# The scan's mix in 64 moving columns: two units per product, half as many products, with the choice of halves on VectorE and the skip term on ScalarE

## The chip, the cores and the metric

The kernel runs on one core of one Trainium2 chip. The metric is the device time of one execution in microseconds (us). The core has five engines with a queue of instructions each: TensorE (PE for its matmuls, PEld for its weight loads), VectorE (DVE), ScalarE (ACT), GpSimd (POOL) and SyncE (SP, which issues the DMAs). An instruction may wait for semaphores that other engines count up.

## The reference

Four layers follow each other, each a mixing layer and a mixture of experts. The change touches only the third mixing layer, a Mamba-2 block whose scan works in chunks of 32 positions, with two heads of eight channels:

```python
def _ssd(x, A, Bm, Cm, chunk):          # x: dt * xs, chunk = 32, NH = 2 heads of HEADDIM = 8
    ...
    L = jnp.where(mask, jnp.exp(jnp.where(mask, seg, 0.0)), 0.0)
    Yd = jnp.einsum('bcln,bcsn,bhcls,bcshp->bclhp', Cc, Bc, L, xc)
    states = jnp.einsum('bcln,bhcl,bclhp->bchpn', Bc, decay_states, xc)
    ...
    Yo = jnp.einsum('bcln,bchpn,bhcl->bclhp', Cc, prev, jnp.exp(ac))
    return (Yd + Yo).reshape(b, l, h, p)
...
    y = _ssd(xs * dt[..., None], dt * A, Bm, Cm, CHUNK)
    y = y + xs * D[None, None, :, None]
    y = y.reshape(b, l, DIN) * jax.nn.silu(z)
```

Yd is what the kernel calls the mix: within a chunk, each position collects the positions before it, weighted by (C·B) times the decay L. `xs * D` is the skip term.

## The kernel before

The scan is the function `mamba_scan`. It goes over 8 images of 1024 positions in 64 steps of 128 positions (`STEPS = B * NB`, `NB = 8`). On the 128 partitions lie 4 quads of 32 rows; a quad holds two of the eight channel groups, and each group has two heads, so a quad has four units (`UNITS4 = 4`: two groups s by two heads h). A step has four chunks of 32 positions.

For step t, TensorE makes the exponents of L (`segment`, one matmul, L2178), the products C·B (`gram`, 16 matmuls of 32x32 weights and 64 moving columns, L2184), the chunk states (`states`, 16 of 32 columns, L2191), and then, for step t-2, the part from the carried state (`past`, 16 of 32 columns, L2197) and the mix (`mix`, 64 of 32 columns, L2204: four chunks by four units by four quads). ScalarE exponentiates L (L2076), takes half of the states (L2083), and copies C in two masked halves and B for step t+2 (`expand`, L2068 and L2070). VectorE folds in the other half of the states (L2118, L2123), scans them (L2131), transposes B and x for step t+2 (L2109), finishes step t-2 (`total`: the past part times its growth, L2152, and the mix plus the skip term, L2156), and makes M, L times C·B (`keep`, L2140). GpSimd scales the transposed x (`early` L1985, `weigh` L1994), masks the states (L2008), copies C (L2003) and gates the output of step t-3 (L2028, L2031). SyncE loads the data of image b+2 while b is computed (segments L1727 and L1731, x, B and C L1711, growth L1720, z L1714).

The order on each engine is written out by hand, with counting semaphores between the engines. TensorE's steps stand in a hardware loop over `i` whose body has two steps, inside a loop over `pair`, two images each. A step of TensorE begins when `keep` and the copy of C of two steps before are done:

```python
for k in range(2):
    t = pair * (2 * NB) + i * 2 + k
    pe.wait_ge(c_kept.sem, c_kept.at(t - 1))
    pe.wait_ge(c_kept_c.sem, c_kept_c.at(t - 1))
    segment(k, i * (2 * P) + k * P); gram(k); states(k); past(k); mix(k)
```

So TensorE may be up to two steps ahead of VectorE. `total` and `keep` on VectorE wait in turn for the mix of the same step (`c_mixed`). The scan stands from about 806 to 1036 us of the profiled execution; its last steps, `past` and `mix` for steps 62 and 63, come after the loop.

## Time and profile before

| what | us |
|---|---|
| median of 3 runs (lowest to highest) | 1711.57 (1709.26 to 1713.65) |
| the profiled execution, its own time | 1713.68 |
| its span, first to last instruction | 1711.9 |
| TensorE's loop of the scan, first segment to the end of step 63 | 806.5 to 1028.3 |
| two steps of that loop at the full clock, undisturbed | 6.03 to 6.08 |

The profile shows each instruction's start and duration on its engine. Busy times of TensorE overlap, since matmuls are pipelined; the distance from start to start of groups tells what a group costs. In the trace one fp32 matmul of the program is two matmul and two weight-load records, so `mix` shows 128 matmuls a step and `gram` 32. "issue" in the column of releasers is idle time for which no other engine is found.

### The profile page before, as it was taken

Reading aid. Unit: us, or ns where it says so; the run is one execution under the profiler, and the core shown is the slowest. Engines: PE = TensorE matmul, PEld = TensorE weight load, DVE = VectorE, ACT = ScalarE, POOL = GpSimd, SP = SyncE. Lnnn points to the kernel's source line nnn. Section 1 sums busy time; section 2 is a strip of 40 time slices with the busy share of each in tenths; the row PEclk is TensorE's granted clock in tenths of the full one; section 3 lists DMA queues with packets and bytes.
Section 4 is the critical chain, followed back from the end, with each engine's and each line's share of the span. In section 5 each row is a group of like instructions: output and inputs, shape, how many; then the busy total and the mean of one; then the engine's idle time right before and its main releaser. Section 6 shows DMA issues by size and latency. Waiting matters only on the chain.

```text
span 1711.9 us, 50067 instructions
## 1 busy us (share of the span) xinstructions
PE 1584.2 (93%) x21004; PEld 711.5 (42%) x21004; DVE 927.4 (54%) x2159; ACT 875.3 (51%) x1198; POOL 510.8 (30%) x685
## 2 busy tenths in 40 slices
PE   6889999999999899898888887899999887999998
PEld 3543333334333333343777773333333422333332
DVE  3675545346765575610566674755543478455542
ACT  3335555565556455553445456455555610556564
POOL 0002232320000456501566672122232253223223
PEclk8999999999999999999899999999999998999999
DMA  6004242310001765177234331233242271422522
GB/s 270 25 2 100 53 98 51 73 52 25 1 1 38 174 156 131 35 263 275 81 105 145 92 135 63 50 71 80 51 92 59 29 66 16 86 60 64 105 57 69
DMA packets 99705, 145.46 MB, mean 85 GB/s; under 512 B 52024, under 2 KB 66488, under 8 KB 98448
## 3 DMA queue, kind: packets, MB, share of 16 engines
q1 hardware_dynamic: 99600, 144.13, 33.6%
q8 instruction: 57, 0.93, 0.2%
q14 instruction: 48, 0.39, 0.1%
HBM read 106.08 MB, written 25.44 MB: 77 GB/s over the span
## 4 chain that ended last, share of the span: by engine, by line
PE 43%; DVE 3%; issue 3%; POOL 2%; ACT 1%; DMA 1%; SPq 0%; DVEq 0%; POOLq 0%; ACTq 0%
PE PS L1031 13%; PE PS L1008 13%; PE PS L2204 5%; PE PS L2184 2%; PE PS L2178 1%; PE PS L2197 1%; PE PS L2191 1%; PE PS L2482 1%; PE PS L973 1%; POOL ARENA L2644 1%; PE PS L2498 1%; DVE ARENA L2607 1%; PE PS L390 1%; PE PS L981 1%; PE PS L400 0%
## 5 line engine op out<-in xcount | busy, mean ns | idle before, releaser
L1092 ACT ACTIVATE ARENA<-PS,W 128x1024 f32<-128x1024 f32 x384 | 408.8, 1111 | 313.7 <-PE PS L1031 214.9
L947 POOL TENSOR_TENSOR ARENA<-ARENA 128x512 f32<-128x512 f32 x168 | 213.4, 1270 | 674.3 <-DVE ARENA L1204 674.2
L1008 PE MATMUL PS<-ARENA,W 64*128 64x512 f32 x1536 | 359.8, 607 | 4.9 <-DVE ARENA L1123 2.4
L1031 PE MATMUL PS<-ARENA,W 128*64 128x512 f32 x1536 | 351.1, 599 | 2.6 <-DVE ARENA L1204 2.6
L1204 DVE SCALAR_TENSOR_TENSOR ARENA<-PS,W,ARENA 128x512 f32<-128x512 f32 x192 | 144.1, 751 | 324.2 <-PE PS L1031 289.5
L1008 PEld LDWEIGHTS PS<-ARENA,W 64*128 64x128 f32 x1536 | 140.2, 186 | 169.6 <-issue 102.5
L1031 PEld LDWEIGHTS PS<-ARENA,W 128*64 128x64 f32 x1536 | 101.9, 137 | 241.1 <-issue 232.8
L663 POOL TENSOR_TENSOR ARENA<-ARENA 128x512 f32<-128x512 f32 x56 | 73.8, 1318 | 249.4 <-DVE ARENA L795 246.7
L2204 PE MATMUL PS<-ARENA 32*32 32x32 f32 x8448 | 104.8, 198 | 5.5 <-issue 5.2
L2204 PEld LDWEIGHTS PS<-ARENA 32*32 32x32 f32 x8448 | 94.2, 107 | 9.1 <-issue 6.4
L749 ACT ACTIVATE ARENA<-PS,W 128x1024 f32<-128x1024 f32 x64 | 67.9, 1110 | 46.0 <-PE PS L683 45.9
L2076 ACT ACTIVATE ARENA<-PS 128x512 f32<-128x512 f32 x64 | 38.2, 597 | 91.5 <-PE PS L2178 91.5
L795 DVE SCALAR_TENSOR_TENSOR ARENA<-PS,W,ARENA 128x512 f32<-128x512 f32 x64 | 47.8, 750 | 52.4 <-PE PS L694 43.5
L683 PE MATMUL PS<-ARENA,W 64*128 64x512 f32 x256 | 64.9, 621 | 4.9 <-ACT ARENA L749 4.3
L1832 PE MATMUL PS<-XN,ARENA 64*128 64x512 f32 (+2 forms) x288 | 64.8, 605 | 4.3 <-DVE ARENA L1878 2.7
L694 PE MATMUL PS<-ARENA,W 128*64 128x512 f32 x256 | 63.9, 605 | 4.6 <-DVE ARENA L795 4.6
L2482 PE MATMUL PS<-ARENA,W 64*64 64x512 f32 x288 | 55.1, 670 | 12.1 <-DVE ARENA L2607 11.1
L1551 PE MATMUL PS<-ARENA 64*128 64x512 f32 x256 | 64.0, 614 | 0.1
L2109 DVE STREAM_TRANSPOSE ARENA<-ARENA 128x256 f32<-128x256 f32 x64 | 26.7, 418 | 67.4 <-PEq L2677 67.4
L1562 PE MATMUL PS<-ARENA 128*64 128x512 f32 x256 | 62.6, 605 | 0.4 <-ACT ARENA L1613 0.3
L1609 ACT ACTIVATE ARENA<-PS 128x1024 f32<-128x1024 f32 x32 | 32.8, 1025 | 58.2 <-PE PS L1551 58.1
L1650 DVE TENSOR_SCALAR ARENA<-PS 128x1024 f32<-128x1024 f32 x32 | 39.2, 1225 | 35.2 <-PE PS L1551 34.8
(243 smaller groups left out, 2212.0 us busy)
## 6 DMA issues: line engine op xcount, KB each, us to landing
ARENA<-scratch_g SPq DMA_DIRECT2D x48, 768.0 KB, 11.9
ARENA<-scratch_g SPq DMA_DIRECT2D x80, 256.0 KB, 5.4
ARENA<-scratch_g SPq DMA_DIRECT2D x16, 512.0 KB, 8.3
W<-w_dram SPq DMA_DIRECT2D x1, 7299.5 KB, 21.1
ARENA<-XN SPq DMA_DIRECT2D x12, 512.0 KB, 3.0
ARENA<-XN SPq DMA_DIRECT2D x24, 256.0 KB, 7.1
scratch_x<-ARENA SPq DMA_DIRECT2D x8, 512.0 KB, 4.4
scratch_b<-ARENA SPq DMA_DIRECT2D x8, 512.0 KB, 3.6
```

The lines of the kernel that those rows point to most:

```text
L663: nc.gpsimd.tensor_tensor(SUM[:, t % 2, :], SUM[:, t % 2, :], TMP[:, e % 2, :], ALU.add)\
L683: last = mm(PS[:, (b % 2) * R + r, :], w(layer + "_w1", b * 128, (b + 1) * 128, half(r)), XS[half(r), k, :], start=True, stop=True)
L749: f(H[:, b, :], PS[:, (b % 2) * R:(b % 2) * R + R, :].rearrange("p a b -> p (a b)"), ACT.Gelu, bias=w(layer + "_b1", b, b + 1)).then_inc(e ...
L947: nc.gpsimd.tensor_tensor(SUM[:, k, :], SUM[:, k, :], TMP[:, e % 2, :], ALU.add)\
L1008: last = mm(PS[:, (u % UPS) * R + r, :], w(layer + "_w1", b * 128, (b + 1) * 128, half(r)), XS[half(r), t % 2, :], start=True, stop=True)
L1031: last = mm(PS[half(r), out_of(e), :], w(layer + "_w2", b * C, (b + 1) * C), H[:, u % HS, r * T:(r + 1) * T], start=part == 0, stop=part = ...
L1092: f(H[:, u % HS, :], PS[:, at:at + R, :].rearrange("p a b -> p (a b)"), ACT.Gelu, bias=w(layer + "_b1", b, b + 1)).then_inc(e_gelu.sem, 1)
L1204: v.scalar_tensor_tensor(by_group(TMP[:, e % 2, :] if e else SUM[:, k, :]), by_group(PS[:, out_of(e), :]), w(layer + "_b2", e, e + 1), WB[ ...
L1551: last = mm(PS[:, 2 * r + h, :], XH[half(r), k, m * TOK:(m + 1) * TOK], XH[half(r), k, h * T:(h + 1) * T], start=True, stop=True)
L1832: last = mm(PS[:, 4 * (u % 2) + 2 * r + h, skip:], wt, XN[half(r), q * S + h * T + skip - back:q * S + (h + 1) * T - back], start=tap == T ...
L2204: last = mm(PS[g, MIXED + k, P + j * CHUNK:P + (j + 1) * CHUNK], XD[g, k, j, u * CHUNK:(u + 1) * CHUNK], M[g, k, u * P + j * CHUNK:u * P + ...
L2482: last = mm(PS[half(r ^ x), kern_bank(m, i, x), :], w("i_ws", at, at + C, half(r)), RR[half(r), q * S + h * T:q * S + (h + 1) * T], start= ...
```

## The change

A product of the mix now takes one head of both groups at once: its weights are the 32x32 block of x of one head (for both groups, in the group's own columns), and its moving operand is the 64 columns of M of that head for both groups. There are four chunks by two heads by four quads, 32 products of 64 columns a step instead of 64 of 32. Each row of the result then has two candidates, of which one belongs to its group. VectorE picks with the 0/1 mask `m_own` in two steps: candidate 0 times mask plus the skip term, then candidate 1 times the other mask plus that. The skip term x·D, which VectorE had folded into its one addition, is now made ahead by ScalarE (`skip`, into `XK`). GpSimd's `weigh` writes x in the new arrangement. Two semaphores of an earlier stage are counted on (`s_relu` as `c_lifted` for the skip term, `s_clip` as `c_begun` for VectorE's first step).

```diff
@@ -335,6 +335,14 @@
             c.base = CREDIT
         loaded.base += 16
 
+        def behind_similarity(done, n):
+            late = Count(done.sem)
+            late.base = done.base + n
+            return late
+
+        c_lifted = behind_similarity(s_relu, Q * JS)
+        c_begun = behind_similarity(s_clip, Q * JS)
+
         def within(block):
 
             return nc.Block() if block is None else nullcontext(block)
@@ -1923,7 +1931,8 @@
             OUT = a.take(2, S)
             L, M = a.take(2, T), a.take(2, T)
             BS, CS, XS, YD = (a.take(2, P) for _ in range(4))
-            XD = a.take(2, SQ4, UNITS4 * (CHUNK + HD))
+            XD = a.take(2, NH * (P + HD))
+            XK = a.take(2, P)
             CE = a.take(2, 2, P)
             SX = a.take(2, SQ4, 2 * DIN)
             DECAY = a.take(2, NB * DIN, SQ4 + 1)
@@ -1934,10 +1943,17 @@
             DTT = ROWS[:, 0:S].rearrange("p (j b u) -> p j b u", j=NCH, b=B)
             DDT = ROWS[:, S:2 * S].rearrange("p (j b u) -> p j b u", j=NCH, b=B)
             SEG, GRAM, OWN, MIXED = 0, 2, 4, 6
-            PAST, MIX = slice(0, P), slice(P, 2 * P)
+            PAST, MIX = slice(0, P), [slice((1 + s2) * P, (2 + s2) * P) for s2 in range(2)]
 
             def pieces(v):
                 return v.rearrange("p (j u q) -> p j u q", u=UNITS4, q=HD)
+
+            def by_head(v):
+                return v.rearrange("p (j s h q) -> p j s h q", s=2, h=NH, q=HD)
+
+            def places(v):
+                v = v.rearrange("p (h c) -> p h c", h=NH)[:, :, 0:P]
+                return v.rearrange("p h (j s c) -> p j s h c", s=2, c=DIN)[:, :, :, :, 0:HD]
 
             def cells(v):
                 return v.rearrange("p (c j) -> p c j", j=SQ4 + 1)
@@ -1990,10 +2006,10 @@
                         b, k, now = whole(t)
                         n = t % NB
                         pool.wait_ge(c_mixed.sem, c_mixed.at(t + 1))
-                        places = XD[:, t % 2].rearrange("p j (u c) -> p j u c", c=CHUNK + HD)
-                        nc.gpsimd.tensor_tensor(places[:, :, :, 0:HD], pieces(XT[:, n, :]),
-                                                DTT[:, n * SQ4:(n + 1) * SQ4, b, :].unsqueeze(3)
-                                                .to_broadcast([P, SQ4, UNITS4, HD]), ALU.mult).then_inc(c_xd.sem, 1)
+                        nc.gpsimd.tensor_tensor(places(XD[:, t % 2]), by_head(XT[:, n, :]),
+                                                DTT[:, n * SQ4:(n + 1) * SQ4, b, :]
+                                                .rearrange("p j (s h) -> p j s h", h=NH).unsqueeze(4)
+                                                .to_broadcast([P, SQ4, 2, NH, HD]), ALU.mult).then_inc(c_xd.sem, 1)
 
                     def keep_c(t):
                         b, k, now = whole(t)
@@ -2083,6 +2099,14 @@
                         f(cells(GAIN[:, t % 2, :])[:, :, 1:], state[:, 0], ACT.Copy, scale=w("m_own", 0, 1))\
                             .then_inc(c_half.sem, 1)
 
+                    def skip(t):
+                        b, k, now = whole(t)
+                        if t % NB == 0:
+                            act.wait_ge(c_in_x[k].sem, c_in_x[k].at((b // 2 + 1) * 16))
+                        if t > 1:
+                            act.wait_ge(c_begun.sem, c_begun.at(t - 1))
+                        f(XK[:, t % 2, :], XBC[k][:, 0, now], ACT.Copy, scale=w("m_skipd")).then_inc(c_lifted.sem, 1)
+
                     expand(0)
                     expand(1)
                     act.wait_ge(cleared.sem, cleared.at(5))
@@ -2091,6 +2115,9 @@
                         take(t)
                         if t + 2 < STEPS:
                             expand(t + 2)
+                        if t:
+                            skip(t - 1)
+                    skip(STEPS - 1)
 
                 @block.vector
                 def _(dve):
@@ -2149,12 +2176,16 @@
                             if b > 1:
                                 dve.wait_ge(c_stored[k].sem, c_stored[k].at(b // 2 * 16))
                         dve.wait_ge(c_mixed.sem, c_mixed.at(t + 3))
+                        dve.wait_ge(c_lifted.sem, c_lifted.at(t + 1))
+                        if t > 1:
+                            dve.wait_ge(c_summed.sem, c_summed.at(t - 1))
+                        v.scalar_tensor_tensor(YD[:, t % 2, :], PS[:, MIXED + t % 2, MIX[0]], w("m_own", 0, 1),
+                                               XK[:, t % 2, :], ALU.mult, ALU.add).then_inc(c_begun.sem, 1)
                         v.tensor_tensor(OUT[:, k, now], PS[:, MIXED + t % 2, PAST], XBC[k][:, 3, now],
                                         ALU.mult)
-                        if t > 1:
-                            dve.wait_ge(c_summed.sem, c_summed.at(t - 1))
-                        v.scalar_tensor_tensor(YD[:, t % 2, :], XBC[k][:, 0, now], w("m_skipd"),
-                                               PS[:, MIXED + t % 2, MIX], ALU.mult, ALU.add).then_inc(c_skipped.sem, 1)
+                        dve.wait_ge(c_begun.sem, c_begun.at(t + 1))
+                        v.scalar_tensor_tensor(YD[:, t % 2, :], PS[:, MIXED + t % 2, MIX[1]], w("m_own", 1, 2),
+                                               YD[:, t % 2, :], ALU.mult, ALU.add).then_inc(c_skipped.sem, 1)
 
                     turn(0)
                     turn(1)
@@ -2199,12 +2230,12 @@
 
                     def mix(k):
                         for j, t in enumerate(SLOTS):
-                            for u in range(UNITS4):
+                            for h in range(NH):
                                 for g in QUADS:
-                                    last = mm(PS[g, MIXED + k, P + j * CHUNK:P + (j + 1) * CHUNK],
-                                              XD[g, k, j, u * CHUNK:(u + 1) * CHUNK],
-                                              M[g, k, u * P + j * CHUNK:u * P + (j + 1) * CHUNK],
-                                              start=u == 0, stop=u == UNITS4 - 1)
+                                    last = mm(PS[g, MIXED + k, P:3 * P].rearrange("p (s t) -> p s t", s=2)[:, :, t],
+                                              XD[g, k, h * P + j * CHUNK:h * P + (j + 1) * CHUNK],
+                                              M[g, k, :].rearrange("p (s h t) -> p s h t", s=2, h=NH)[:, :, h, t],
+                                              start=h == 0, stop=h == NH - 1)
                         last.then_inc(c_mixed.sem, 1)
 
                     fill(SEG + 1, 4)
```

TensorE's loop body before, which is the place of the mix (L2178 segment with its waits, L2184 gram, L2191 states, L2197 past, L2204 mix):

```order
L2178 MATMUL PS<-W 128x512
L2184 MATMUL PS<-ARENA 32x2x32 x16
L2191 MATMUL PS<-ARENA 32x32 x16
L2197 MATMUL PS<-ARENA 32x32 x16
L2204 MATMUL PS<-ARENA 32x32 x64
```

And the same rows of the change (L2209 segment, L2215 gram, L2222 states, L2228 past, L2235 mix):

```order
L2209 MATMUL PS<-W 128x512
L2215 MATMUL PS<-ARENA 32x2x32 x16
L2222 MATMUL PS<-ARENA 32x32 x16
L2228 MATMUL PS<-ARENA 32x32 x16
L2235 MATMUL PS<-ARENA 32x2x32 x32
```

Nothing has moved; the last row has half as many matmuls, of the shape that gram has. VectorE's step in the middle of the loop, before, with the semaphores each row waits for (L2123 and L2131 carry, L2109 turn, L2152 and L2156 total, L2140 keep, L2118 the carry of the next step):

```order
L2123 SCALAR_TENSOR_TENSOR ARENA<-PS,W,ARENA 128x16x4 [waits c_half]
L2131 SCALAR_TENSOR_TENSOR ARENA<-ARENA 128x80 [waits c_taken,c_added,c_carryx]
L2109 STREAM_TRANSPOSE ARENA<-ARENA 128x2x128 [waits c_xd,c_states]
L2152 TENSOR_TENSOR ARENA<-PS,ARENA 128x128 [waits c_mixed]
L2156 SCALAR_TENSOR_TENSOR ARENA<-ARENA,W,PS 128x128 [waits c_summed]
L2140 TENSOR_TENSOR ARENA<-ARENA,PS 128x512 [waits c_mixed,c_gram,c_exp]
L2118 COPY ARENA<-ARENA 128x16 [waits c_carried]
```

And in the change (L2182, L2184 and L2187 are total):

```order
L2150 SCALAR_TENSOR_TENSOR ARENA<-PS,W,ARENA 128x16x4 [waits c_half]
L2158 SCALAR_TENSOR_TENSOR ARENA<-ARENA 128x80 [waits c_taken,c_added,c_carryx]
L2136 STREAM_TRANSPOSE ARENA<-ARENA 128x2x128 [waits c_xd,c_states]
L2182 SCALAR_TENSOR_TENSOR ARENA<-PS,W,ARENA 128x128 [waits c_summed,s_relu,c_mixed]
L2184 TENSOR_TENSOR ARENA<-PS,ARENA 128x128
L2187 SCALAR_TENSOR_TENSOR ARENA<-PS,W,ARENA 128x128 [waits s_clip]
L2167 TENSOR_TENSOR ARENA<-ARENA,PS 128x512 [waits c_mixed,c_gram,c_exp]
L2145 COPY ARENA<-ARENA 128x16 [waits c_carried]
```

One row has come in, two of the three rows of total read PSUM as their first operand, and the wait for GpSimd's sum (`c_summed`) stands one row earlier. ScalarE's step in the change ends with one new row, L2108, behind the copies for step t+2 and ahead of the next step's exponential (L2092):

```order
L2092 ACTIVATE ARENA<-PS 128x512 [waits c_kept,c_seg]
L2099 ACTIVATE ARENA<-PS,W 128x16x4 [waits c_carried,c_states]
L2084 ACTIVATE ARENA<-ARENA,W 128x128 [waits c_gram]
L2084 ACTIVATE ARENA<-ARENA,W 128x128
L2086 ACTIVATE ARENA<-ARENA 128x128
L2108 ACTIVATE ARENA<-ARENA,W 128x128 [waits s_clip]
```

The other five rows stand as they did.

## Rows read from the trace of the kernel before

**Rows 1.** The page: chain that ended last, shares by line; then the stage's matmul groups.

```profile
PE PS L1031 13%; PE PS L1008 13%; PE PS L2204 5%; PE PS L2184 2%; PE PS L2178 1%; PE PS L2197 1%; PE PS L2191 1%; PE PS L2482 1%; PE PS L973 1%; POOL ARENA L2644 1%; PE PS L2498 1%; DVE ARENA L2607 1%; PE PS L390 1%; PE PS L981 1%; PE PS L400 0%
...
L2204 PE MATMUL PS<-ARENA 32*32 32x32 f32 x8448 | 104.8, 198 | 5.5 <-issue 5.2
```

**Rows 2.** Waits from 827 to 1028: line, whom for, us, times, longest.

```profile
POOL ARENA L1985 <- DVE ARENA L2109: 57.0, 56, 2.4
DVE ARENA L2123 <- ACT ARENA L2083: 42.5, 58, 1.6
...
PE PS L2178 <- issue: 17.5, 27, 0.7
```

**Rows 3.** TensorE in time, undisturbed, full clock: start, duration, idle before.

```profile
1003.70 0.65 PE L2184 MATMUL PS<-ARENA 32*32 32x64 f32 x32
1004.17 0.45 PE L2191 MATMUL PS<-ARENA 32*32 32x32 f32 x31
...
1004.45 0.46 PE L2197 MATMUL PS<-ARENA 32*32 32x32 f32 x30
...
1004.75 1.30 PE L2204 MATMUL PS<-ARENA 32*32 32x32 f32 x127
1006.13 0.39 PE L2178 MATMUL PS<-W 92*128 x1
...
1009.47 0.38 PE L2178 MATMUL PS<-W 92*128 x1 [0.68 <-issue]
```

**Rows 4.** VectorE in time there, without a wait between second and last.

```profile
1007.80 0.28 DVE L2123 SCALAR_TENSOR_TENSOR ARENA<-PS,W,ARENA 128x64 f32<-128x64 f32 x1 [0.42 <-ACT ARENA L2083]
...
1009.14 0.32 DVE L2156 SCALAR_TENSOR_TENSOR ARENA<-ARENA,W,PS 128x128 f32<-128x128 f32 x1
1009.39 0.67 DVE L2140 TENSOR_TENSOR ARENA<-ARENA,PS 128x512 f32<-128x512 f32 x1
1009.99 0.30 DVE L2118 COPY ARENA<-ARENA 128x16 f32<-128x16 f32 x1
```

**Rows 5.** ScalarE in time there, from a copy to the next exponential.

```profile
1011.00 0.68 ACT L2068 ACTIVATE ARENA<-ARENA,W 128x128 f32<-128x128 f32 x2
...
1012.63 0.60 ACT L2076 ACTIVATE ARENA<-PS 128x512 f32<-128x512 f32 x1 [0.75 <-PE PS L2178]
```

**Rows 6.** TensorE in time, mixes that take longer at the full clock, and a gram.

```profile
837.38 1.71 PE L2204 MATMUL PS<-ARENA 32*32 32x32 f32 x118
...
843.95 0.65 PE L2184 MATMUL PS<-ARENA 32*32 32x64 f32 x32
...
992.09 1.89 PE L2204 MATMUL PS<-ARENA 32*32 32x32 f32 x127
```

**Rows 7.** SyncE in time, the DMA issues at the same moments.

```profile
843.11 2.58 SPq L1731 DMA_DIRECT2D W<-scratch_acc  x4
...
990.12 2.57 SPq L1720 DMA_DIRECT2D ARENA<-scratch_eac  x4
```

**Rows 8.** Windows: us, busy per engine (instructions), granted clock, DMA share, GB/s.

```profile
817.10:823.15 6.05, 4.61 (x258) 4.07 (x262) 1.91 (x5) 1.69 (x5) 1.60 (x5) 0.50 0.49 148
...
1004.65:1010.70 6.05, 5.29 (x469) 4.64 (x458) 4.55 (x14) 3.38 (x10) 4.36 (x13) 1.00 0.01 1
```

**Rows 9.** TensorE in time at the lower clock: a gram, its states, a mix.

```profile
819.81 1.08 PE L2184 MATMUL PS<-ARENA 32*32 32x64 f32 x32
820.66 0.65 PE L2191 MATMUL PS<-ARENA 32*32 32x32 f32 x32
...
821.53 1.91 PE L2204 MATMUL PS<-ARENA 32*32 32x32 f32 x128
823.39 0.60 PE L2178 MATMUL PS<-W 92*128 x1
```

**Rows 10.** TensorE in time, the loop's first pass.

```profile
806.50 0.38 PE L2178 MATMUL PS<-W 92*128 x1 [1.66 <-POOL ARENA L1985]
...
810.41 1.00 PE L2204 MATMUL PS<-ARENA 32*32 32x32 f32 x68 [1.82 <-issue]
```

## Prediction

> **What bounds the kernel now.** I first read the chain that ended last, by line: it runs on TensorE for most of its length, and the scan's matmuls have their part in it, the mix of L2204 with 5% the largest [rows 1]. What TensorE saves in the scan is therefore saved in the end, as long as TensorE stays what the scan waits for. The waits show that it is: over the loop VectorE waits 42.5 us for the states that ScalarE takes out of PSUM, GpSimd waits 57.0 us for VectorE's transpose, and TensorE's segment has idle time almost only with no other engine named [rows 2]. That idle time comes once in two steps, at the end of the loop body, as in the 0.68 us ahead of the segment at 1009.47 [rows 3].
>
> Then I read two steps in time where nothing disturbs them. Two steps take 6.05 us, 3.02 a step. Gram's 32 matmul records of 64 columns take 0.47 us from its start to that of the states, and the states' 32 records of 32 columns take 0.28 us to the start of past [rows 3]. So 64 columns cost 14.7 ns and 32 columns 8.8 ns a record: not the same, and not double.
>
> Not all steps are like this. The mix row is 1.30 us long when undisturbed, but 1.7 to 2.1 us in eighteen steps at the full clock, the first and last of which are shown [rows 6]. There TensorE pauses for some 0.15 to 0.25 us after each burst of about 50 matmul records, and these steps coincide with SyncE issuing the four-piece loads of segments or growth, 2.6 us for four [rows 7]. About nine more of the 66 mixes lie in stretches at the lower of the clock's two levels, 1.2 GHz [rows 8].
>
> **The mix itself.** 128 records of 32 columns become 64 of 64 columns, with the pattern that gram has in all three operands. Before: 128 x 8.8 ns = 1.12 us. After: 64 x 14.7 ns = 0.94 us. That is 0.18 us a step. At the lower clock gram takes 0.85 us from start to start, so 64 such records take 1.70 us, and the mix now takes 1.86 up to the next segment with its last matmul's drain [rows 9]: nothing is gained there. With 57 of 66 mixes at the full clock the term is 57 x 0.18 = 10.3 us, and it is the firm one.
>
> The Trainium skill has a rule by which the gain would be larger: "TensorE: Matmul & The Clock Gate", section on the back-to-back issue gap, lists one floor of about 60 cycles for 1 to 64 columns, so that 64 columns would cost as much as 32 and the mix would halve, to 0.56 us. The trace's gram does not agree for these fp32 products (14.7 against 8.8 ns).
>
> **The pauses.** The eighteen disturbed mixes are on average 0.6 us too long, 11 us in all. What the pauses depend on is not shown outright. If TensorE's queue runs dry after so many instructions while SyncE issues, then a step with 81 matmuls in the program in place of 113 asks for 28% fewer, and in the mix at hardly more than half the rate (14.7 ns a record against 8.8), and most pauses vanish. If a pause is a fixed time that SyncE's issue takes from TensorE, nothing is gained. The gram at 843.95 runs while SyncE issues and has the same 0.65 us as the undisturbed one [rows 3, 6, 7]: at that rate there was no pause, though part of this may be what the queue held ahead. Bounds 0 and 11 us; I take 8, nearer to what gram shows.
>
> **First pass and tail.** The first two steps take from 806.50 to about 819.3 (the third's gram begins at 819.81, half a microsecond after its segment [rows 9]), 12.8 us where 6.05 is usual, with idle times like the 1.82 us ahead of the mix's second half that no engine explains [rows 10]; they occur only as the loop body is first run, so I read them as the loading of its instructions. A body with 28% fewer matmuls should lose about that share of the 6.7 us: 1.9. Bounds 0 and 4 (two such idle times); I take 2.
>
> **What VectorE pays.** One more scalar_tensor_tensor a step, 128x128 out of PSUM. The nearest row is the one it stands beside: from L2156 to the next start 0.25 us, 0.32 long [rows 4]. The second step waits for the first, but the product with the growth stands between them, and its start comes 0.5 us after the first's; the first takes 0.32, so I cost that wait at nothing (bound: 0.15 us a step). VectorE back to back needs from 1007.80 to the end of the copy at 1010.29, 2.49 us a step [rows 4]; with the new row 2.74. TensorE's step after the change is 3.02 - 0.18 = 2.84. So VectorE's addition is hidden, but by 0.1 us a step only: it is what comes next. Its lateness within a step does no harm, since TensorE waits for the keep of two steps before. After the loop, the last two steps' totals stand bare: 2 x 0.25 = 0.5 us on the path.
>
> **What ScalarE and GpSimd pay.** ScalarE's skip is one scaled copy of 128x128, 0.34 us by the pair of such copies in 0.68, and ScalarE then waits 0.75 us for the next segment even in the short steps [rows 5]; the step is 0.18 shorter, and 0.75 - 0.34 - 0.18 leaves 0.2. VectorE needs the skip term a whole step later. Without that cover it would be 0.34 us a step in the chain of exponential and keep. GpSimd's weigh goes over as many elements as before; GpSimd waits about 1 us a step for VectorE (57.0 us in 56 waits), so even a weigh that took 0.3 longer would be covered [rows 2]. The wait for GpSimd's sum stands now about 0.2 us sooner in VectorE's step, ahead of the first pick; keep is queued behind it, and TensorE waits for keep two steps later. No DMA is added or moved; SyncE's loads wait for the totals, which end 0.25 us later in a step, with an image's time (some 25 us) ahead of their use.
>
> **The sum.** 10.3 + 8 + 2 - 0.5 = 19.8 us less. The profiled execution took 1713.68 us, so 1693.9; it lies 2.1 above the median of the runs, so about 1692.
>
> **Rivals.** (a) The forecast, the mix's own gain and most of the pauses: 1692, its own range 1687 to 1696. Chance 0.58.
>
> (b) The pauses stay, since they belong to SyncE's issue: 10.3 + 2 - 0.5 = 11.8 less, 1700. For it: they come with SyncE's rows. Against: none fell in gram. Chance 0.19.
>
> (c) VectorE becomes the bound, at 2.9 to 2.95 us a step instead of 2.74, if the wait between its two picks and the scan's longer form (it and others stretch where GpSimd works at the same time) cost 0.15 to 0.2. Then an undisturbed step gains only 0.1, 6 us in all, but pauses of TensorE no longer count: 6 + 10 + 2 - 0.5, about 1694 to 1697. The waits for the mix would vanish from VectorE. Chance 0.08.
>
> (d) 64 columns cost no more than 32 in the mix. It would take 0.56 us, TensorE's step 2.46, and VectorE's 2.74 would bound: 0.28 x 57 = 16, with 11 of pauses and 2: 1683. Only the size of gram's records speaks against it, but that is the same form. Chance 0.05.
>
> (e) It does nothing: the step is set by something that I took for slack. Every wait of the loop points to TensorE, so 1711 with chance 0.05.
>
> (f) Slower: the clock. TensorE stands idle for 0.68 us at each loop end [rows 3], now out of a shorter body. If this brought on stretches at 1.2 GHz, a step from its gram to the next segment takes 3.58 us there [rows 9] against 2.43 [rows 3], 1.15 more. It decides from 17 additional slow steps (19.8 / 1.15); all 57 would make 1692 + 66 = 1758. Against it: the granted clock is 1.00 with this idle time in the present loop [rows 8], the busy share hardly changes (5.29 of 6.05 us now; 0.36 less of both after), and it fell only around longer idle times. Chance 0.05.
>
> **Numbers.** Predicted 1692. The range 1683 to 1702 takes in (a) to (d) and the ends of the pauses' bounds, and leaves out (e), (f) and tails of the others. A measurement of this kernel can tell about 0.3%, 5 us, from no change; (a) to (d) lie beyond it with 0.90, (e) within with 0.05, and (f) is slower with 0.05; some of (f) would be small. So faster 0.91, same 0.05, slower 0.04.
>
> **What would show it.** Mix rows of about 1.1 us with 63 or 64 records; the distance of two undisturbed steps 5.7 us instead of 6.05; VectorE's step with two rows out of PSUM of 0.32 to 0.34 and its wait for ScalarE's take almost gone in every second step; ScalarE's skip of 0.34 to 0.39 with a wait for segment still behind it; disturbed mixes that are at most 0.2 longer than the others. I am wrong if mix records come further apart than gram's, if the distance of two steps follows VectorE's row of instructions without gaps, if the pauses stand where they stood, or if the clock falls inside the loop.

## The result, and the profile after

The changed kernel takes 1671.53 us (median of 4 runs, 1668.37 to 1673.82), beside 1711.01 for the kernel before (4 runs, 1709.26 to 1713.65): a ratio of 0.9762, 95% interval 0.9748 to 0.9776, so 39.5 us less. The prediction was 19.8 less, so the direction was right and the gain twice the forecast. The same kernel run again later gave 1668.71 beside 1709.79, ratio 0.9763 (0.9736 to 0.9789).

The profiled execution after took 1668.37 us with a span of 1666.5, the one before 1713.68 with 1711.9. By the spans that is 45.4 less, since the one profiled before lies at the top of its runs and the one after is the fastest of its own. So I compare a stretch: from the first gram to the gate's first matmul (L2279 before, L2310 after). It took 229.5 us before and takes 187.1 after, and 187.3 in the profile of the repeated run. The scan alone gained 42 us; what else differs between profiles is variation.

The page's chain by line, and the group of the mix, which is now L2235 (4224 matmul records in place of 8448; columns as in [rows 1]):

```profile
PE PS L1039 14%; PE PS L1016 14%; PE PS L2235 4%; PE PS L2215 2%; PE PS L2513 1%; PE PS L2209 1%; PE PS L2228 1%; PE PS L981 1%; PE PS L2222 1%; PE PS L2529 1%; DVE ARENA L2638 1%; POOL ARENA L2675 1%; PE PS L398 1%; PE PS L989 1%; PE PS L408 1%
...
L2235 PE MATMUL PS<-ARENA 32*32 32x64 f32 x4224 | 77.5, 217 | 2.5 <-issue 2.5
```

TensorE in time, two undisturbed steps after (start, duration, idle before; L2209 segment, L2215 gram, L2222 states, L2235 mix):

```profile
964.41 0.38 PE L2209 MATMUL PS<-W 92*128 x1 [0.49 <-issue]
964.72 0.65 PE L2215 MATMUL PS<-ARENA 32*32 32x64 f32 x32
965.18 0.45 PE L2222 MATMUL PS<-ARENA 32*32 32x32 f32 x31
...
965.76 1.11 PE L2235 MATMUL PS<-ARENA 32*32 32x64 f32 x63
966.80 0.39 PE L2209 MATMUL PS<-W 92*128 x1
...
968.17 1.11 PE L2235 MATMUL PS<-ARENA 32*32 32x64 f32 x63
969.72 0.38 PE L2209 MATMUL PS<-W 92*128 x1 [0.44 <-issue]
```

Compare with [rows 3]. The mix row is 1.11 us long where it was 1.30. From segment to segment the first step takes 2.39 us (966.80 - 964.41) and the second, at whose end the loop body ends, 2.92; before, they took 2.74 and 3.30 (3.34 in the rows shown). Two steps take 5.31 us where they took 6.05: 0.74 less, twice the 0.36 forecast. And segment now starts before the mix row's end: from the mix row's start to segment 1.04 us, before 1.38.

VectorE after, from the first row of one step's totals to that of the next (L2182 and L2187 are the two picks):

```profile
967.18 0.31 DVE L2182 SCALAR_TENSOR_TENSOR ARENA<-PS,W,ARENA 128x128 f32<-128x128 f32 x1
967.41 0.28 DVE L2184 TENSOR_TENSOR ARENA<-PS,ARENA 128x128 f32<-128x128 f32 x1
967.61 0.34 DVE L2187 SCALAR_TENSOR_TENSOR ARENA<-PS,W,ARENA 128x128 f32<-128x128 f32 x1
967.86 0.68 DVE L2167 TENSOR_TENSOR ARENA<-ARENA,PS 128x512 f32<-128x512 f32 x1
...
969.64 0.31 DVE L2182 SCALAR_TENSOR_TENSOR ARENA<-PS,W,ARENA 128x128 f32<-128x128 f32 x1
```

967.18 to 969.64 is 2.46 us, in a short step that TensorE does in 2.39; over two steps TensorE needs 5.31, VectorE twice 2.46 (4.92), so that TensorE remains the bound by 0.2 us a step. The waits from 817 to 983 agree (columns as in [rows 2]): VectorE waits for ScalarE's states in 25 steps, before in 58, and TensorE's segment still with no engine named:

```profile
POOL ARENA L2001 <- DVE ARENA L2136: 22.8, 37, 2.3
PE PS L2209 <- issue: 15.2, 30, 0.9
DVE ARENA L2150 <- ACT ARENA L2099: 10.4, 25, 0.9
```

ScalarE after: the skip (L2108) stands directly ahead of the exponential (L2092), which waits for segment 0.67 us in one step and not in the next:

```profile
964.82 0.60 ACT L2092 ACTIVATE ARENA<-PS 128x512 f32<-128x512 f32 x1 [0.67 <-PE PS L2209]
...
966.72 0.39 ACT L2108 ACTIVATE ARENA<-ARENA,W 128x128 f32<-128x128 f32 x1
967.23 0.60 ACT L2092 ACTIVATE ARENA<-PS 128x512 f32<-128x512 f32 x1
```

Where did the 42 us come from? I read the start of segment in each of the 64 steps, as in the rows above, and added up pairs of steps (us):

| part of the scan | before | after | less |
|---|---|---|---|
| 31 pairs and one short step at their undisturbed length | 190.3 | 167.0 | 23.3 |
| first two pairs, beyond that | 8.6 | 5.1 | 3.5 |
| the other 29 pairs, beyond that | 18.9 | 6.5 | 12.4 |
| last mix of the loop to the gate | 10.7 | 7.5 | 3.1 |

The undisturbed lengths are 6.05 and 5.31 a pair (2.74 and 2.39 the short step). The four sum to 42.3. Of each entry in the third line 1.35 us is no disturbance, but the end of the outer loop over image pairs, three times 0.45.

### The profile page after: what moved, and what is told of

Read it like the earlier page. It is cut to its first block, busy times and chain, and to the rows that moved or that the text cites. A ratio compares the mean times of both kernels' runs of the same rounds, so it can differ in the third digit from the quotient of the medians.

```text
span 1666.5 us, 41817 instructions
## 1 busy us (share of the span) xinstructions
PE 1554.1 (93%) x16780; PEld 684.9 (41%) x16780; DVE 940.8 (56%) x2223; ACT 893.8 (54%) x1262; POOL 509.8 (31%) x685
## 4 chain that ended last, share of the span: by engine, by line
PE 43%; DVE 4%; issue 2%; POOL 1%; ACT 1%; DMA 1%; SPq 0%; DVEq 0%; POOLq 0%; ACTq 0%
PE PS L1039 14%; PE PS L1016 14%; PE PS L2235 4%; PE PS L2215 2%; PE PS L2513 1%; PE PS L2209 1%; PE PS L2228 1%; PE PS L981 1%; PE PS L2222 1%; PE PS L2529 1%; DVE ARENA L2638 1%; POOL ARENA L2675 1%; PE PS L398 1%; PE PS L989 1%; PE PS L408 1%
## 5 line engine op out<-in xcount | busy, mean ns | idle before, releaser
L2235 PE MATMUL PS<-ARENA 32*32 32x64 f32 x4224 | 77.5, 217 | 2.5 <-issue 2.5
L2235 PEld LDWEIGHTS PS<-ARENA 32*32 32x32 f32 x4224 | 66.4, 106 | 3.2 <-issue 2.9
L2092 ACT ACTIVATE ARENA<-PS 128x512 f32<-128x512 f32 x64 | 38.2, 597 | 35.3 <-PE PS L2209 33.2
```

The costliest lines, as they stand in the source:

```text
L2235: last = mm(PS[g, MIXED + k, P:3 * P].rearrange("p (s t) -> p s t", s=2)[:, :, t], XD[g, k, h * P + j * CHUNK:h * P + (j + 1) * CHUNK], M[ ...
```

## The experiments

Three things were larger than forecast or had a disputed cause: the undisturbed step, the pauses, and the cover on VectorE. My theory of the undisturbed step: at 32 columns TensorE takes matmuls as fast as they are issued, so nothing is queued ahead, and what its sequencer does at the end of a step (waits, at the end of a body also a branch and register instructions) stands bare before the next segment. At 64 columns matmuls take longer than their issue, instructions gather ahead, and part of that work hides behind the mix. The rivals: that distance belongs to the mix's own end or to the number of its matmuls. For the pauses: either the rate of issue decides (pauses show where 32-column products use instructions up as fast as they come), or the number of matmuls in a step does.

**Gram last in the step, in the kernel before.** All work stays; only what stands ahead of segment changes, from 32-column products to gram's of 64 columns.

```diff
 segment(k, i * (2 * P) + k * P)
-gram(k)
 states(k)
 past(k)
 mix(k)
+gram(k)
```

> The kernel before with one change of order: in each step of TensorE gram (64 columns) comes last, behind the mix, instead of second. Theory Q (TensorE's queue): where products of 32 columns come one after the other, the issue of their instructions is the limit (4 records per 17.6 ns), so at the end of a step nothing is queued ahead and the waits, register operations and the branch stand bare; behind products of 64 columns, which the array needs longer for, they are taken while the array still works. Then the last matmul of a step and the next segment come 0.15 us closer (0.28 to 0.13 within the loop body, 0.82 to 0.67 at its end), two undisturbed steps take 5.75 instead of 6.05 us and the time falls by 9 to 10 us. Rival D: the shorter distance of the change belongs to its mix (half as many results to add up and write); then the distances stay at 0.28 and 0.82 and the time within 3 us.

Measured 1698.65 us beside 1712.65 (13 runs): ratio 0.9911 (0.9883 to 0.9939), 14 us less. TensorE in time (L2184 is gram, now the last of a step, L2178 segment):

```profile
999.70 0.63 PE L2184 MATMUL PS<-ARENA 32*32 32x64 f32 x30
...
1000.77 0.38 PE L2178 MATMUL PS<-W 92*128 x1 [0.44 <-issue]
...
1002.78 0.63 PE L2184 MATMUL PS<-ARENA 32*32 32x64 f32 x30
1003.34 0.39 PE L2178 MATMUL PS<-W 92*128 x1
```

Segment starts ahead of the end of gram's row, 0.56 us after its start, and at the body's end the idle time is 0.44, as in the change, in place of 0.68. From the last matmul record's start to segment it is 0.15 and 0.66 us, before 0.27 and 0.82. Two steps take 5.66 us, 0.39 less than before, with the same 113 matmuls a step. The theory holds; the rivals by the mix's end or the number of matmuls don't. Of the 0.39, 0.28 is these two distances; the other 0.1 lies where gram stood: the states' first record came 0.04 us behind gram's last, while behind the mix gram's first record starts 0.02 us ahead of the mix's last.

**Three of the four units, in the kernel before.** The mix has 48 products of 32 columns, 97 matmuls a step; one unit's share of the mix is left out.

```diff
-for u in range(UNITS4):
+for u in range(UNITS4 - 1):
...
-start=u == 0, stop=u == UNITS4 - 1)
+start=u == 0, stop=u == UNITS4 - 2)
```

> The kernel before with three of the four units in the mix, 48 products of 32 columns a step instead of 64 (the part of the fourth unit is left out of the output). Theory Q: still limited by issue, so the mix shrinks by 32 records x 8.8 ns = 0.28 us, the distances to the next segment stay at 0.28 and 0.82 us, two undisturbed steps take 5.49 us; pauses while SyncE issues get shorter but stay, since the instructions are asked for just as fast: time 18 us from the records, and up to 8 from pauses, first pass and clock, so 18 to 26 less. Rival D: the distances shrink along with the mix, to 0.24 and 0.78, two steps 5.41. Rival for the pauses (a count of instructions decides): with 97 matmuls a step they shrink by half.

Measured 1691.21 beside 1712.65: ratio 0.9873 (0.9847 to 0.99), 21 us less. TensorE in time, an undisturbed mix with the segment behind it, and a disturbed one:

```profile
913.21 1.60 PE L2204 MATMUL PS<-ARENA 32*32 32x32 f32 x95
...
990.80 1.03 PE L2204 MATMUL PS<-ARENA 32*32 32x32 f32 x95
991.91 0.39 PE L2178 MATMUL PS<-W 92*128 x1
```

Two steps take 5.52 us (5.49 expected), the distances to segment stay at 0.27 and 0.82, and the 29 pairs are 18.5 us over their undisturbed length: all as before, with fewer matmuls in a step and a shorter mix. So neither the distance nor the pauses follow the number of matmuls. In the first two pairs 6.65 us are over, between before and after.

**No loads of segments and growth inside the loop, in the kernel before.** Images 2 to 7 compute with the data of images 0 and 1 (GpSimd and VectorE wait for those loads alone); the values are wrong from there, the work on the compute engines is the same.

```diff
-sp.wait_ge(c_seg.sem, c_seg.at((b + 1) * NB))
-load_segments(sp, b + 2)
...
-load_growth(sp, b + 2)
```

> The kernel before without the loads of segments and growth for images 2 to 7 (their decay data is left out, images 0 and 1's stand in). Theory P: SyncE's issue of these loads makes the pauses in TensorE's instructions, and the pauses ahead of the outer loop's branch bring the clock down at images 2, 4 and 6; then every mix row from 829 us on is 1.30 us, the granted clock stays at 1.00 inside the loop, and the time falls by 13 (pauses) + 4 (clock) = 15 to 18 us. Rival: the clock falls because of the idle time at the outer loop's branch alone; then the three stretches stay and the time falls by 11 to 13. Rival: pauses come of the other transfers (x, B, C, z, output); then they stay and the time is within 3 us.

Measured 1695.86 beside 1712.65: ratio 0.9897 (0.9869 to 0.9924), 17 us less. The 29 pairs are 1.4 us over their undisturbed 6.05, which is the outer loop's ends alone. All mixes past the first two pairs look like these two (three lines up in the file, L2201 is the mix), and the window beside them has the granted clock 1.00 (columns as in [rows 8]):

```profile
854.47 1.30 PE L2201 MATMUL PS<-ARENA 32*32 32x32 f32 x127
...
857.81 1.30 PE L2201 MATMUL PS<-ARENA 32*32 32x32 f32 x127
```

```profile
852.00:858.00 6.00, 5.23 (x462) 4.58 (x451) 4.54 (x14) 3.29 (x11) 4.43 (x13) 1.00 0.26 89
```

SyncE's loads by these two calls make the pauses, 17.6 us of them. The edit takes away the issues and the transfers together; the trace of the kernel before tells them apart. Past 825 us its mixes have 77 places where the next record comes more than 0.08 us after the last. 67 of them lie within an issue of SyncE's and the other ten begin within 0.45 us of the end of one, while transfers went on for some 66 us of the loop outside these times and no pause fell there. So the pauses go with the issue, not with the data in motion. The loads also brought the clock down: before, there are three stretches of 3.4 us at the lower level inside the loop past its first pass, at 868.7, 923.3 and 977.9, each among pauses; here and after the change there are none. A window of before around the first of them:

```profile
865.50:871.50 6.00, 4.89 (x288) 4.17 (x275) 2.88 (x10) 1.79 (x6) 3.21 (x10) 0.77 0.14 21
```

A separate gain from that, on top of the pauses, is not seen: with gram last the clock stayed at 1.00 too, and its 29 pairs were still 17.7 us over.

**The new work alone, in the kernel before.** ScalarE's skip and VectorE's second pick are added, both picks from the one mix that is there; TensorE is left as it was.

```diff
+f(XK[:, t % 2, :], XBC[k][:, 0, now], ACT.Copy, scale=w("m_skipd"))
...
-v.scalar_tensor_tensor(YD[:, t % 2, :], XBC[k][:, 0, now], w("m_skipd"), PS[:, MIXED + t % 2, MIX], ALU.mult, ALU.add)
+v.scalar_tensor_tensor(YD[:, t % 2, :], PS[:, MIXED + t % 2, MIX], w("m_own", 0, 1), XK[:, t % 2, :], ALU.mult, ALU.add)
+v.scalar_tensor_tensor(YD[:, t % 2, :], PS[:, MIXED + t % 2, MIX], w("m_own", 1, 2), YD[:, t % 2, :], ALU.mult, ALU.add)
```

> The kernel before with the change's part of VectorE and ScalarE alone: ScalarE makes the skip term, VectorE finishes the mix in two masked steps (both on the same 128 columns, whose masks add up to one), while TensorE and GpSimd stay as before. The forecast's cost of these: hidden behind TensorE in the loop, 0.5 us after it; so within 2 us of before. Rival: VectorE's extra 0.25 us a step reaches TensorE, 8 to 16 us slower.

Measured 1711.33 (10 runs) beside 1712.65: ratio 0.9987 (0.9973 to 1.0002), no difference that can be told. The scan's stretch takes 230.6 us, 1.1 more than before. Of that, 0.85 lies in the first two pairs, which differ by about as much between two profiles of one kernel (5.1 and 5.7 us over in the change and in its repeat), and 0.25 in the other 29 pairs. From the last mix of the loop to the gate it is 10.6 us as before, so the 0.5 that the prediction charged there does not show either. The added work is hidden.

**The change with the first pick alone.** VectorE's row of instructions gets shorter again; the mix of every second group is left out of the output. The one pick stands behind the product with the growth, and ScalarE's skip waits for it.

```diff
-act.wait_ge(c_begun.sem, c_begun.at(t - 1))
+act.wait_ge(c_skipped.sem, c_skipped.at(t - 1))
...
-v.scalar_tensor_tensor(YD[:, t % 2, :], PS[:, MIXED + t % 2, MIX[0]], w("m_own", 0, 1), XK[:, t % 2, :], ALU.mult, ALU.add)
...
-dve.wait_ge(c_begun.sem, c_begun.at(t + 1))
-v.scalar_tensor_tensor(YD[:, t % 2, :], PS[:, MIXED + t % 2, MIX[1]], w("m_own", 1, 2), YD[:, t % 2, :], ALU.mult, ALU.add)
+v.scalar_tensor_tensor(YD[:, t % 2, :], PS[:, MIXED + t % 2, MIX[0]], w("m_own", 0, 1), XK[:, t % 2, :], ALU.mult, ALU.add)
```

> The change with only the first of VectorE's two picks (the mix of every second group is left out of the output), so VectorE's step is 0.25 us shorter. Theory: the step of the change is TensorE's (2.40 and 2.92 us, with VectorE's 2.46 back to back hidden), so two undisturbed steps stay at 5.31 us and the time lies within 3 us of the change, at most 1 us less after the loop. Rival: VectorE bounds the change in every second step; then two steps fall to about 5.1 and the time by 6 to 8 us.

Measured 1671.16 (4 runs) beside 1710.5 (10 runs): ratio 0.9778 (0.975 to 0.9805). TensorE's segments, first and last of two steps (L2206):

```profile
966.50 0.38 PE L2206 MATMUL PS<-W 92*128 x1 [0.49 <-issue]
...
971.81 0.38 PE L2206 MATMUL PS<-W 92*128 x1 [0.44 <-issue]
```

Two steps take 5.31 us, as in the change, and the stretch 187.0. VectorE is not the bound after the change; its second pick costs nothing in the loop.

**The change with each product of the mix made twice.** 64 products of 64 columns, 128 records, and 113 matmuls a step as before the change, but at the slower rate; the mix comes out doubled.

```diff
-for h in range(NH):
+for n in range(2 * NH):
+    h = n % NH
...
-start=h == 0, stop=h == NH - 1)
+start=n == 0, stop=n == 2 * NH - 1)
```

> The change with each product of the mix made twice (64 products of 64 columns a step, the output's mix part doubled): as many matmuls a step as before the change, 113, but asked for at the rate of 64 columns. Theory R: the pauses come where instructions are asked for at the rate of 32-column products; then the pauses and slow stretches beyond the undisturbed steps stay at about 5 us over the loop or fall below, as in the change. Rival N: the number of instructions a step decides; then they come back to some 15 to 18 us, as before the change. Either way two undisturbed steps take 5.31 + 2 x 0.93 = 7.2 us and the time is 60 us above the change.

Its single run took 1736.76 us, 65 above the change. Two steps take 7.10 us undisturbed, with segment still 0.15 and 0.66 us behind the last mix record: as in the change, with twice its products. Below, a mix beside SyncE's issue, one without, and the issue (it stands ahead of the mix by 0.6 us and lasts 2.62):

```profile
866.63 2.15 PE L2236 MATMUL PS<-ARENA 32*32 32x64 f32 x127
...
1025.94 2.00 PE L2236 MATMUL PS<-ARENA 32*32 32x64 f32 x127
```

```profile
866.00 2.62 SPq L1739 DMA_DIRECT2D W<-scratch_acc  x4
```

The mix beside the issue is 0.15 us longer than the other, where in the kernel before it was 0.4 to 0.6 [rows 6, 3]. The 29 pairs are 7.6 us over 7.10 each (4.7 over 7.2), against 18.9 before: 113 matmuls a step with little of the pauses. With three units, the same rate and fewer matmuls, they stayed. It is the rate that decides, not the number. What SyncE's issue holds up inside TensorE's supply of instructions, no run shows.

**Four steps in the loop body, on top of the change**, so that the bare end of the body comes half as often.

```diff
-with pe.Fori(0, NB) as i:
-    for k in range(2):
-        t = pair * (2 * NB) + i * 2 + k
+with pe.Fori(0, NB // 2) as i:
+    for m in range(4):
+        k = m % 2
+        t = pair * (2 * NB) + i * 4 + m
...
-        segment(k, i * (2 * P) + k * P)
+        segment(k, i * (4 * P) + m * P)
```

> The change with four steps in TensorE's loop body instead of two, so 16 loop ends fewer. By theory Q a loop end costs 0.53 us (2.92 against 2.40 us), so four steps take 10.1 instead of 10.6 us and the loop 8 us less; the first pass loads a body twice as long, 3 to 4 us more; VectorE's 2.46 takes back 1 to 2. Net 2 to 5 us faster than the change. Rival: a body of twice the length isn't held ready and its instructions are loaded in every pass; then it is slower by 10 us or more.

Measured 1668.75 (6 runs, 1664.97 to 1680.52): ratio to before 0.9757 (0.9725 to 0.9789), as the change itself; the 2 to 5 us expected did not come. The stretch takes 187.7 us, 0.6 more than the change. From the first step's segment to the last's it is 2.5 us less, although the first four steps, now the first pass, took 19.6 us in place of 15.7. Behind the loop it was given back: from the last step's segment to the gate 11.9 us, in the change 8.9. The last mixes in time:

```profile
988.56 0.76 PE L2235 MATMUL PS<-ARENA 32*32 32x64 f32 x16
990.69 1.50 PE L2235 MATMUL PS<-ARENA 32*32 32x64 f32 x46 [1.36 <-issue]
```

An idle time with no engine named stands here as in the kernel before, where it was 1.65 us (shown below), and the clock falls to the lower level about it. So both ends of the loop, not its middle, decide what a longer body is worth.

**Segment last in the step, on top of the change.** A matmul of 4 columns takes the waits at the step's start, segment follows the mix, and ScalarE takes the states ahead of the exponential.

```diff
-segment(k, i * (2 * P) + k * P)
+mm(PS[:, SEG + k, 0:4], FIXED[0:SEG_K, bass.ds(i * (2 * P) + k * P, P)], MOVE[0:SEG_K, 0, bass.ds(i * (2 * P) + k * P, 4)], start=True, stop=True)
 gram(k)
 states(k)
 past(k)
 mix(k)
+segment(k, i * (2 * P) + k * P)
```

> The change with the segment's matmul at the end of each step of TensorE instead of its beginning (ScalarE takes the states ahead of the exponential), and a four-column matmul of the segment's form in its old place, which holds the waits. Theory Q: the 512 columns of the segment keep the array busy for 0.31 us, in which the waits and the branch are taken; the step loses up to 0.15 us in the loop body and 0.3 us at its end, and pays 0.1 for the small matmul: two steps about 5.1 instead of 5.31 us, the time 4 to 8 us less than the change. Rival D: the distances at the end of a step are drain and not bookkeeping; then it is 3 to 6 us slower, by the small matmul. A second rival: the later segment delays ScalarE's exponential and VectorE's keep, and TensorE waits for them; slower by more.

Measured 1666.89 us (5 runs): ratio to before 0.975 (0.9725 to 0.9776). TensorE in time (L2252 is the small matmul, L2209 segment):

```profile
964.02 1.11 PE L2235 MATMUL PS<-ARENA 32*32 32x64 f32 x63
965.06 0.39 PE L2209 MATMUL PS<-W 92*128 x1
...
965.58 0.16 PE L2252 MATMUL PS<-W 92*128 x1
965.68 0.65 PE L2215 MATMUL PS<-ARENA 32*32 32x64 f32 x32
...
967.77 0.39 PE L2209 MATMUL PS<-W 92*128 x1
```

Segment's 128x512 product now runs while the next step's bookkeeping does; two steps take 5.11 us in place of 5.31. With no waits between them, segment comes 0.15 us behind the last mix record. That is the distance that the change has within its body with the waits, so there the bookkeeping is wholly covered. The stretch takes 184.1 us, 3.1 less than the change, and not the 4 to 8 expected: the 29 pairs lie 8.1 us over their undisturbed length (6.5 in the change), and from the last mix to the gate it takes 1.6 us longer.

**The change and this version again, side by side**, in 5 rounds.

> The change once more, on one chip with the next kernel and the kernel before: 39 to 42 us less than before.

> The change with the segment last, once more beside the change: by theory Q's account (two undisturbed steps 5.11 instead of 5.31 us) 5 to 6 us less than the change; if the first comparison was chance, within 2 us of it.

The change took 1668.71 (1664.44 to 1677.03) and the version with segment last 1669.2 (1664.34 to 1670.77); beside 1709.79, ratios 0.9763 (0.9736 to 0.9789) and 0.975 (0.9732 to 0.9769). In the profiles the stretch is 187.3 and 185.0 us, so the scan does gain 2 to 3 us, but not the 5 to 6 expected, and the whole kernel's times can't tell the two apart. Which of them is the better kernel stays open.

## Why the prediction missed its size

**The mix itself (10.3 forecast, 23.3 measured) is the step that failed.** The prediction priced the records, 1.12 against 0.94 us, and took the distance from the mix to the next segment as it stood. The records came as priced or a little better: 14.4 ns each, the mix 0.91 us from first to last start, where the 128 took 1.13, so 0.22 a step instead of 0.18. But the distance from the last record to segment fell as well, from 0.27 to 0.15 us within the body and from 0.82 to 0.66 at its end, 0.15 a step on average: together the 0.37 that a step gained. That is bookkeeping which was bare behind issue-limited products and is partly covered behind longer ones; the row that should have warned me is the 0.68 us idle ahead of segment with "issue" as its releaser [rows 3], which I took as fixed. In the trace, TensorE's register instruction at the body's end starts 0.23 us ahead of the last mix record after the change (968.84 against 969.07), before the change 0.06 ahead (1008.54 against 1008.60). The Trainium skill, "TensorE: Matmul & The Clock Gate", section "Architectural detail: the array is 16× 32×32, not 1× 128×128", gives TensorE a queue depth of 64; the trace agrees in that it shows a lead, though not the depth. The other part of the miss: I multiplied by 57 steps only, the lower clock's steps counted as no gain. Inside the loop their cause went with the pauses; in the first pass the clock still fell, and what that costs is in the table's second line. At their undisturbed length all 63 steps gained. Of the 13 us missed, by these numbers, some 2 are the records, 8.5 the distance and 2 the six steps.

**The pauses (8 forecast within 0 to 11; 12.4 measured).** The cause was the one I leant to, the rate at which instructions are asked for while SyncE issues. The size was taken from the visible part alone. Worked out by phase over the 29 pairs, mixes at the full clock were 12.1 us over before, near the 11 that the eighteen long rows gave, and all mixes are 1.7 over after. What I left out is the six steps touched by the lower clock inside the loop, 4.5 us over, pauses included, and they vanished too. Some came back: the past products, still 32 columns wide, went from 1.65 to 2.2 us over. The disturbed mixes after look as the prediction said, at most 0.2 longer; here TensorE and, during it, SyncE:

```profile
878.93 1.30 PE L2235 MATMUL PS<-ARENA 32*32 32x64 f32 x63
```

```profile
879.29 2.60 SPq L1739 DMA_DIRECT2D W<-scratch_acc  x4
```

The window around them has the full clock, where the one of before had 0.77:

```profile
877.00:883.00 6.00, 5.58 (x356) 4.71 (x347) 5.07 (x18) 4.43 (x15) 5.08 (x15) 1.00 0.15 20
```

**First pass and tail (2 forecast, 6.6 measured).** The first two pairs lost 3.5 of their 8.6 us over (6.7 of them in the first pair, which is what I had read): 113 matmuls a step cost 8.6 us there, 97 cost 6.65, 81 cost 5.1, and a body of four steps of 81 took 3.9 more over its first four steps than the change. That agrees with a cost that grows with the body, my reading, but at more than its share of matmuls. The profile's DMA queue 8 shows what the idle times go with: it moves packets of 16 KB of the kind "instruction", three in the first two steps before, two after and five in the first four steps of the longer body. Its idle times after, ahead of the mix's remaining products (compare [rows 10]):

```profile
808.00 0.30 PE L2235 MATMUL PS<-ARENA 32*32 32x64 f32 x4 [1.38 <-issue]
...
812.05 1.28 PE L2235 MATMUL PS<-ARENA 32*32 32x64 f32 x38 [1.11 <-issue]
```

The tail I had not worked out by itself. The last two mixes stand after the loop. Before, the second was cut by an idle time of 1.65 us with no engine named:

```profile
1029.72 1.94 PE L2204 MATMUL PS<-ARENA 32*32 32x32 f32 x128
...
1034.05 1.09 PE L2204 MATMUL PS<-ARENA 32*32 32x32 f32 x105 [1.65 <-issue]
```

After, the first of them is 1.05 long at the full clock and the idle time is gone:

```profile
988.06 1.05 PE L2235 MATMUL PS<-ARENA 32*32 32x64 f32 x61
```

From the loop's last mix to the gate that makes 3.1 us less, VectorE's two bare picks included, which I had charged with 0.5 by themselves. Fewer matmuls alone do not do away with this idle time: with four steps in the body it is back with as few. It too goes with an instruction packet: one lands at 1032.55 us before, as the idle time begins, and at 989.39 with four steps in the body, while in the change none comes between the end of the loop and 989.51, when the last mix is running. With each product made twice a packet lands between the last mixes and no such idle time follows. So a packet alone does not make the idle time either; that TensorE sits waiting for it is argued, not shown. I had not worked out any of this, and what the tail gained is luck.

**VectorE, ScalarE, GpSimd.** Hidden, as forecast: the added work alone moved nothing, and the change without the second pick was no faster. VectorE's step came out at 2.46 us rather than 2.74: the 2.49 I read ran to the end of its last row, about 0.1 behind the point where the next row may start, and in it the scan of the states took 0.48 us, where in the 2.46 it took 0.32. Rival (c) falls with that. ScalarE's skip takes 0.39 us, and its wait for segment is gone in every second step, where I had left 0.2; nothing waits for ScalarE in turn that TensorE would feel.

**The other rivals.** (b): the pauses did belong to SyncE's issue, as that rival said, yet they did not stay. The prediction set the issue and the rate of the matmuls against each other; a pause of the old size needs both. (d), 64 columns at the cost of 32, the one that came nearest in time: its price for the records is refuted, 14.4 ns against 8.8. So is, for these products, the floor that the Trainium skill's "TensorE: Matmul & The Clock Gate" lists in its section on the back-to-back issue gap, with one figure for 1 to 64 columns. (f): past the first pass the clock did not fall in the loop; the three stretches at the lower level went.

## What to carry to other kernels

Where a row of small matmuls is limited by issue, count the bare time around it (waits, branches, pauses while another engine issues) as part of what a wider product saves, and not only the records. A pause whose cause is known still has a condition: look which rows beside the same cause do not pause, and price all the stretches that come with it, lower clock included. And a loop body made longer to save its ends is paid for in its first pass and, here, behind the loop, so that the whole stretch has to be timed.

## What the runs showed of the hardware

SyncE's issue of four-piece loads, 2.6 us each, slowed TensorE's products of 32 columns, 17.6 us over the scan, and hardly those of 64 columns (5.1 us after the change, 6.45 less the loop ends, 2.2 of it in the past products, which kept 32), though what these loads bring is used only an image later. Why the issue slows TensorE stays open. The distance from the last matmul record to segment at the loop body's end, whose idle time has no engine named, was bookkeeping of TensorE's own queue, and it shrank from 0.82 to 0.66 us with longer products ahead of it. The longer idle times with no engine named, in the first pass and behind the loop (1.65 us before, 1.36 with four steps in the body), stand beside 16 KB packets of instructions.
